# First layer of a four-layer attention chain: value projection behind the product of keys and transposed image

**Profile.** One profiled execution on the slowest core, in us unless ns is written; L12 is line 12 of the kernel. 1 busy time (PEld: TensorE's weight loads), 2 busy tenths in 40 slices (PEclk: granted clock), 3 DMA queues, 4 the chain that ended last, 5 costly groups with the idle time before them and its releaser, 6 DMA issues.

```text
span 206.4 us, 3350 instructions
## 1 busy us (share of the span) xinstructions
PE 194.5 (94%) x984; PEld 138.4 (67%) x988; DVE 148.3 (72%) x403; ACT 103.6 (50%) x281; POOL 46.5 (23%) x78
## 2 busy tenths in 40 slices
PE   6979999977998999999999999999999999999994
PEld 2658888864554666678677677666867766775582
DVE  0467878875344876886977977867788697796893
ACT  2234444433214515766586486456576658443740
POOL 0023222210000112262153052244226215111000
PEclk9999999999969999999999999979999999999999
DMA  5133334430000000000100010010010010000003
GB/s 176 54 102 102 102 108 123 121 146 0 2 0 2 3 0 0 0 0 3 42 10 0 3 51 0 0 51 0 0 51 2 2 44 10 0 19 34 0 0 105
DMA packets 5340, 7.56 MB, mean 37 GB/s; under 512 B 720, under 2 KB 3152, under 8 KB 5328
## 3 DMA queue, kind: packets, MB, share of 16 engines
q1 hardware_dynamic: 4896, 7.01, 10.6%
q10 hardware_dynamic: 432, 0.40, 0.6%
HBM read 5.32 MB, written 2.10 MB: 36 GB/s over the span
## 4 chain that ended last, share of the span: by engine, by line
PE 79%; issue 10%; DVE 7%; POOL 2%; ACT 1%; POOLq 0%; DVEq 0%
PE bank L575 7%; PE bank L556 6%; PE bank L519 6%; PE bank L376 5%; PE bank L368 5%; PE bank L464 4%; PE bank L538 4%; PE bank L453 4%; PE bank L386 3%; PE bank L488 3%; PE bank L512 3%; PE bank L407 3%; PE bank L495 3%; PE bank L549 3%; PE bank L541 3%
## 5 line engine op out<-in xcount | busy, mean ns | idle before, releaser
L1360 POOL TENSOR_TENSOR probs<-exp,rcp 128x256 f32<-128x256 f32 x25 | 15.5, 618 | 64.1 <-DVE rcp L1079 53.9
L376 PE MATMUL bank<-mats,x_slot 128*128 128x256 f32 x64 | 18.4, 436 | 1.1 <-DMA mats<-mats_dram 0.7
L368 PE MATMUL bank<-zeros 128*128 128x512 bf16 x58 | 17.5, 438 | 1.5 <-DVE zeros L907 1.2
L575 PE MATMUL bank<-probs_T,vals 128*128 128x256 f32 x64 | 16.9, 392 | 0.4 <-DVE vals L1163 0.3
L1342 POOL TENSOR_TENSOR keys<-exp,rcp 128x256 f32<-128x256 f32 x15 | 9.3, 638 | 34.6 <-DVE rcp L932 34.6
L1370 POOL TENSOR_TENSOR rstd<-var,minus_half 128x2 f32<-128x2 f32 x8 | 8.4, 1051 | 38.2 <-DVE var L1138 38.2
L556 PE MATMUL bank<-k,q 128*128 128x256 f32 x64 | 16.8, 390 | 0.1
L376 PEld LDWEIGHTS bank<-mats,x_slot 128*128 128x128 f32 x64 | 13.0, 216 | 5.3 <-DMA x_slot<-x 1.6
L795 ACT ACTIVATE exp<-bank,negmax 128x256 f32<-128x256 f32 x32 | 14.9, 470 | 3.2 <-DVE negmax L1074 3.0
L519 PE MATMUL bank<-probs_T,vals 128*128 128x256 f32 x64 | 16.3, 392 | 0.0
L821 ACT ACTIVATE exp<-bank,negmax 128x256 f32<-128x256 f32 x32 | 14.9, 477 | 2.0 <-DVE negmax L1167 1.5
(11 more groups left out here) (131 smaller groups left out, 434.4 us busy)
## 6 DMA issues: line engine op xcount, KB each, us to landing
x_slot<-x SPq DMA_DIRECT2D x16, 128.0 KB, 2.2
x_all<-x SPq DMA_DIRECT2D x8, 256.0 KB, 3.1
out<-out_all SPq DMA_DIRECT2D x7, 256.0 KB, 2.0
mats<-mats_dram SPq DMA_DIRECT2D x1, 704.0 KB, 4.8
mats<-mats_dram ACTq DMA_DIRECT2D x1, 256.0 KB, 4.4
out<-out_all SPq DMA_DIRECT2D x2, 128.0 KB, 1.8
mats<-mats_dram ACTq DMA_DIRECT2D x1, 128.0 KB, 3.8
vecs<-vecs_dram ACTq DMA_DIRECT2D x1, 8.0 KB, 4.7
```

Source lines behind the costliest of these rows:

```text
L368: pe.matmul(spare[:, :], zeros[:, 0:128], zeros[:, :], start=True, stop=True)
L376: mm = pe.matmul(KV0[e][:, j * 2 * C:(j + 1) * 2 * C], x_slot[:, e, j * 128:(j + 1) * 128], mat("kv0_T"), start=True, stop=True)
L575: mm = pe.matmul(on.attended[e][:, 0:N], vals3[:, e, m * C:(m + 1) * C], probs3_T[:, e, m * N:(m + 1) * N], start=(m == 0), stop=(m == CH ...
L1360: pool.tensor_tensor(probs[:, e, 0:N], exps[:, e, 0:N], rcp[:, n:n + 1].to_broadcast([128, N]), ALU.mult)
```

**Old kernel.**

| What | Number |
|---|---|
| timed runs, median (lowest, highest) | 205.57 us (205.15, 207.53) |
| span of the profiled execution | 206.4 us |
| TensorE (PE) busy | 194.5 us, 94% |
| VectorE (DVE) busy | 148.3 us, 72% |
| ScalarE (ACT) busy | 103.6 us, 50% |
| GpSimd (POOL) busy | 46.5 us, 23% |
| projection of the first stage, L376 | 18.4 us, 64 passes |
| keys on GpSimd, L1342 | 9.3 us, 15 instructions of 638 ns mean |

**Reference program.**

```python
q = proj(Wq)
k = proj(Wk)
v = proj(Wv)
k = jax.nn.softmax(k, axis=-2)
context = jnp.einsum('bhdn,bhen->bhde', k, v)
out = jnp.einsum('bhdn,bhde->bhen', q, context)
out = out.reshape(Bb, Cc, Hh, Ww)
out = jnp.einsum('oc,bchw->bohw', Wo, out)
y = out + x
mean = jnp.mean(y, axis=(0, 2, 3), keepdims=True)
var = jnp.var(y, axis=(0, 2, 3), keepdims=True)
```

**Change tried.** The value projection is linear, so Wv (x keysT) = (Wv x) keysT. The kernel after projects keys alone, multiplies the transposed image (xT, laid out on the host and loaded as a second input) with the keys, and applies Wv to this product of a pair. x and xT are loaded without waits, each to a place of its own. The head mask moves from VectorE to GpSimd, except for the last pair; it reads a copy that ScalarE makes of the bank. ScalarE's copies of values become copies of the new product and of the context. The order within a step changes on each engine, and the loop of the device is unrolled. mats comes in pieces of 64 and 320 KB in place of 128 and 256 KB.

```diff
 MAT_PARTS = [
-    [("kv0_T", 2 * C)],
-    [("o0_T", C), ("q0", C), ("ident", C), ("head_mask", C)],
+    [("k0_T", C)],
+    [("v0_T", C), ("head_mask", C), ("o0_T", C), ("q0", C), ("ident", C)],
...
-            with eng.Fori(3, NP) as f:
+            for f in range(3, NP):
                 step(f, f - 1, f - 2, f - 3)
...
# sync
+                sp.dma_start(x_all[:, e * N:(e + 1) * N], x_d[:, e * N:(e + 1) * N]).then_inc(x_in[0][e], 16)
+            for f in range(NP):
+                if f > 0:
+                    sp.dma_start(x_all[:, f * PN:(f + 1) * PN], x_d[:, f * PN:(f + 1) * PN]).then_inc(x_in[f][0], 16)
+                sp.dma_start(xT_all[:, f * PN:(f + 1) * PN], xT_d[:, f * PN:(f + 1) * PN]).then_inc(xT_in[f], 16)
...
# tensor
+            def project0(f, e, first):
...
+                if not first:
+                    pe.wait_ge(shifted0_ready, f * PI + e - 1)
                 for j in range(CH):
+                    mm = pe.matmul(K0[e][:, j * C:(j + 1) * C], x_all[:, f * PN + e * N + j * 128:f * PN + e * N + (j + 1) * 128],
+                                   mat("k0_T"), start=True, stop=True)
+                mm.then_inc(k0_done, 1)
...
+            def pixel_keys0(f):
+                pe.wait_ge(xT_in[f], 16)
                 for e in range(PI):
+                    pe.wait_ge(keys0_ready, f * PI + e + 1)
                     for j in range(CH):
+                        mm = pe.matmul(GRAM0[:, e * C:(e + 1) * C], xT_all[:, f * PN + (e * CH + j) * C:f * PN + (e * CH + j + 1) * C],
                                        keys0[:, e, j * HEADS:(j + 1) * HEADS, :],
                                        start=(j == 0), stop=(j == CH - 1))
+                mm.then_inc(gram0_done, 1)
+
+            def context0(f):
+                pe.wait_ge(gram0_ready, f + 1)
+                pe.matmul(CTX0[:, 0:PI * C], mat("v0_T"), gram0[:, :], start=True, stop=True).then_inc(ctx0_done, 1)
...
             def step0(f, c, m, s):
                 if f is not None:
                     for e in range(PI):
-                        kv0(f, e, first=(c is None))
+                        project0(f, e, first=(c is None))
+                if m is not None:
+                    context_o0(m)
+                if c is not None:
+                    pixel_keys0(c)
                 if m is not None:
                     mix0_T(m)
                 if c is not None:
+                    if m is None:
+                        pe.wait_ge(mats_in[1], 16)
                     context0(c)
                 if m is not None:
-                    residual0(m, last=(c is None))
-                if c is not None:
-                    if m is None:
-                        pe.wait_ge(mats_in[1], 16)
-                    context_o0(c)
+                    residual0(m, first=(s is None))
...
# scalar
             def step0(f, c, m, s):
+                if s is not None:
+                    y0_of(s, last=False)
+                if m is not None:
+                    ctx_o0_of(m)
                 if f is not None:
-                    for e in range(PI):
-                        exp0_of(f, e, first=(c is None))
-                        vals0_of(f, e, first=(c is None))
-                if f is not None and m is not None:
-                    y0_of(m, last=False)
-                if c is not None:
-                    ctx_o0_of(c)
-                if f is None:
-                    y0_of(m, last=(c is None))
+                    exp0_of(f, 0, first=(c is None))
+                if c is not None:
+                    gram0_of(c)
+                if f is not None:
+                    exp0_of(f, 1, first=(c is None))
+                    if c is not None:
+                        ctx0_all_of(c)
+                if f is None and c is None:
+                    y0_of(m, last=True)
...
# vector
             def step0(f, c, m, s):
                 if f is not None:
-                    negmax0_of(f, 0)
-                    shifted0_of(f, 0)
+                    for e in range(PI):
+                        negmax0_of(f, e)
+                        shifted0_of(f, e)
                 elif c is not None:
                     last_keys0_of(c, 1)
+                if s is not None:
+                    stats0_of(s, last=False)
                 if m is not None:
                     mix0_of(m)
                 if f is not None:
-                    negmax0_of(f, 1)
-                    shifted0_of(f, 1)
-                if c is not None:
-                    if m is None:
-                        dve.wait_ge(mats_in[1], 16)
-                    ctx0_of(c)
-                if s is not None:
-                    stats0_of(s, last=False)
-                if f is not None:
                     rcp0_of(f, first=(c is None))
...
# gpsimd
             def keys0_of(f, e, first):
                 pool.wait_ge(rcp0_ready, f + 1)
                 if not first:
-                    pool.wait_ge(ctx0_done, f)
+                    pool.wait_ge(gram0_done, f)
                 pool.tensor_tensor(keys0[:, e], exp0[:, e], rcp0[:, e, :].unsqueeze(2).to_broadcast([128, CH * HEADS, HD]),
                                    ALU.mult).then_inc(keys0_ready, 1)
 
+            def ctx0_of(f):
+                pool.wait_ge(ctx0_all_ready, f + 1)
+                pool.tensor_tensor(ctx0[:, :, :], ctx0_all[:, :, :], mat("head_mask").unsqueeze(1).to_broadcast([128, PI, C]),
+                                   ALU.mult).then_inc(ctx0_ready, 1)
+
             for e in range(PI):
                 keys0_of(0, e, first=True)
-            with pool.Fori(1, NP - 1) as f:
+            pool.wait_ge(mats_in[1], 16)
+            for f in range(1, NP - 1):
                 for e in range(PI):
                     keys0_of(f, e, first=False)
+                ctx0_of(f - 1)
             keys0_of(NP - 1, 0, first=False)
-
+            ctx0_of(NP - 2)
```

More of the change, by code:

```diff
@@ L66, in __init__, with conv_attention_chain @@
         self.attended = [score[0], values]
-def conv_attention_chain(nc, x_d, mats_d, vecs_d, out_d):
+def conv_attention_chain(nc, x_d, xT_d, mats_d, vecs_d, out_d):
     ctx = ExitStack()
@@ L119, in conv_attention_chain @@
         x_all = sb("x_all", 128, B * N)
-        x_slot = sb("x_slot", 128, PI, N)
         negmax0 = sb("negmax0", 128, PI, CH * HEADS)
@@ L126, in conv_attention_chain @@
         keys0 = sb("keys0", 128, PI, CH * HEADS, HD)
-        vals0 = sb("vals0", 128, PI, CH, C)
+        xT_all = sb("xT_all", 128, B * CH * C)
+        gram0 = sb("gram0", 128, PI * C)
+        ctx0_all = sb("ctx0_all", 128, PI, C)
         ctx0 = sb("ctx0", 128, PI, C)
@@ L187, in conv_attention_chain @@
         bank = [ctx.enter_context(nc.psum_tensor(f"bank{i}", [128, PN], F32)) for i in range(8)]
-        KV0, CTX0, CTX_O0, MIX0, Y0 = bank[0:2], bank[2], bank[3], bank[4], bank[5]
+        K0, GRAM0, CTX0, CTX_O0, MIX0, Y0 = bank[0:2], bank[2], bank[7], bank[3], bank[4], bank[5]
         PROJ1, VALS1, SCORE1 = bank[0], bank[1], bank[2]
@@ L199, in conv_attention_chain @@
         vecs_in = sem("vecs_in")
-        x_all_in = sem("x_all_in")
-        x_slot_in = [sem(f"x_slot_in{e}") for e in range(PI)]
+        x_in = [[sem(f"x_in{f}_{e}") for e in range(PI if f == 0 else 1)] for f in range(NP)]
+        xT_in = [sem(f"xT_in{f}") for f in range(NP)]
         stored = sem("stored")
-        kv0_done = sem("kv0_done")
+        k0_done = sem("k0_done")
+        gram0_done = sem("gram0_done")
         ctx0_done = sem("ctx0_done")
@@ L214, in conv_attention_chain @@
         keys0_ready = sem("keys0_ready")
-        vals0_ready = sem("vals0_ready")
+        gram0_ready = sem("gram0_ready")
+        ctx0_all_ready = sem("ctx0_all_ready")
         ctx0_ready = sem("ctx0_ready")
@@ L326, in _ @@
         def _(sp):
[L327 to L332, removed]
             for e in range(PI):
-                load_slot(0, e)
-            load_pair(0)
-            for e in range(PI):
[L338 to L348, removed]
+                sp.dma_start(x_all[:, e * N:(e + 1) * N], x_d[:, e * N:(e + 1) * N]).then_inc(x_in[0][e], 16)
[3 more added lines that the diff above has]
+                sp.dma_start(xT_all[:, f * PN:(f + 1) * PN], xT_d[:, f * PN:(f + 1) * PN]).then_inc(xT_in[f], 16)
             lo, hi = MAT_SPAN[2]
@@ L368, in keep_clock @@
                     pe.matmul(spare[:, :], zeros[:, 0:128], zeros[:, :], start=True, stop=True)
-            def kv0(f, e, first):
-                pe.wait_ge(x_slot_in[e], f * 16 + 16)
+            def project0(f, e, first):
+                if f == 0 or e == 0:
+                    pe.wait_ge(x_in[f][e], 16)
                 if not first:
-                    pe.wait_ge(vals0_ready, f * PI + e - 1)
+                    pe.wait_ge(shifted0_ready, f * PI + e - 1)
                 for j in range(CH):
[L376 to L383, removed]
+                    mm = pe.matmul(K0[e][:, j * C:(j + 1) * C], x_all[:, f * PN + e * N + j * 128:f * PN + e * N + (j + 1) * 128],
```

(84 more changed lines are left out.)

**Outcome.** The kernel now needs 2.7% more time.

| | before | after |
|---|---|---|
| timed median | 205.58 us (203.18 to 207.53) | 210.73 us (209.63 to 213.54) |
| span of the profiled execution | 206.4 us | 210.4 us |
| PE busy | 194.5 us, 94% | 193.1 us, 92% |
| first stage ends at, by the chain of waits | 49.76 us | 55.37 us |

The kernel is slower by 2.7%: the ratio, which leaves out runs over 1.5% above the fastest of their kernel (the profiled run of the kernel after, 213.54 us, is one), is 1.0274, with a 95% interval of 1.0207 to 1.0341. PE has less to do and ends later.

The account below looks back on a forecast made before the run. The prediction took a once-per-pair loop through GpSimd's mask, 5.60 us against 4.66, to bound the first stage: six pairs +5.6 us, tail about +1.9, start about -1.9, so 205.6 + 5.6 = 211.2 us, range 207.8 to 215.5.

Parts of the forecast that it names:

- The limit moves from TensorE to the loop: First stage: TensorE stops being the limit; a once-per-pair loop through GpSimd's mask takes 5.60 us against 4.66, six pairs +5.6 us.
- the handover behind the mask: Loop term between GpSimd's mask and TensorE's context_o0: 0.15 us, an estimate.
- the stretch from the start of mix0_T to the sums: Loop terms: 0.63 us from mix0_T's start to VectorE, the addition 0.42, a gap of 0.04.
- The work taken from TensorE brings nothing while the loop sets the pair: First stage: about 0.5 us less TensorE work per pair, some 3 us if TensorE stayed the limit, which it does not.
- The start: First projection, 3.78 us for both halves, at half the columns and x without reuse of slots: about -1.9 us.
- the sinking clock that the forecast feared: TensorE's clock sinks in its new waits, making the kernel slower than the forecast sum; no size or separate chance given.
- The tail: End of the first stage: one more copy, product and mask, about +1.9 us, an estimate.
- The other side: Mask early enough on GpSimd to leave the loop: pair about 4.1 us, kernel about 201; faster by over 2% had 0.06.

**Why the prediction was right, and where steps of it missed.**

**The main cause.** The change made the kernel slower because it put the head mask behind the next pair's keys on GpSimd, and so into a loop that runs once per pair: keys 1.20 us and mask 0.69 on GpSimd, context_o0 0.71, key product 0.91 and mix0_T on TensorE, mix0, sums and inverse on VectorE, and keys again. The loop takes 5.50 us in the trace of the changed kernel, and a pair took 4.66 before. With only the mask put ahead of the keys on GpSimd a pair takes 4.37 us and the kernel 207.35 us against 210.73; with the mask on VectorE, the rest of the change kept, 4.38 us and 203.73 us, 1.0% faster than before the change; with the mask done twice 6.18 us and 216.28 us.

**The limit moves from TensorE to the loop: right.** The forecast added up 5.60 us from durations of the kernel before, and 5.50 came. That its sum came so near is in part luck, as the errors of its terms cancel: the mask was put at 0.60 us and took 0.69, context_o0 at 0.51 and took 0.71, while the handover behind the mask was put at 0.15 and took 0.04, and the stretch from the start of mix0_T to the sums at 0.63 + 0.42 + 0.04 = 1.09, where 29.02 - 28.22 = 0.80 us lie between the end of the key product and the sums. For six pairs the forecast was 5.6 us, the traces show 33.54 - 28.08 = 5.46. The Trainium skill, page "GPSIMD Engine Reference", section "Engine selection", calls a two-input elementwise operation on GpSimd about twice as slow as on VectorE. The trace is near it, with 0.72 to 0.73 us by the timeline for the mask on GpSimd, and 0.41 to 0.42 on VectorE before the change. This difference of 0.3 us is not the cause: with the same slow instruction ahead of the keys a pair takes 4.37 us, as with the mask on VectorE.

**The work taken from TensorE brings nothing while the loop sets the pair: right.** TensorE's busy time fell from 194.5 to 193.1 us and the time rose. A rival was that the new copy and value product, which stand between the key product and the output, set the pair. Without them in the computation a pair still took 5.49 us and the kernel 212.06 us, so they lie beside the loop.

**The start: near in size, in part for another reason.** With the projection at half the columns and x loaded without reuse of slots, 1.9 us were forecast; the inverse of pair 1 ends 2.24 us earlier. All of it is gained by the end of the first pair's inverse, 10.83 - 8.40 = 2.43 us earlier: the first projection took 2.07 us in place of 3.78, and began at 3.85 us (3.93 to 4.39 in the other runs) in place of 4.58, once a first piece of mats of 64 KB in place of 128 was in, a gain that the forecast did not have. From there to the inverse of pair 1 nothing more came: 4.64 us, with the granted clock down at 0.50, against 4.45 before. With the mask on VectorE, where the clock stayed at 1.00, it was 3.88. So the sinking clock that the forecast feared did come, but in the start alone; the loop stood at 1.00.

**The tail: the step that missed.** The forecast put 1.9 us for one more copy, product and mask; 2.39 us were measured, and more than half of them for other reasons. Without value product and copy the tail took 8.79 us, as with them, so both are worth nothing there: by the chain, VectorE's addition runs beside the value product, and the output product waits for it anyway. The mask counts: done twice, it makes the tail 61.58 - 52.12 = 9.46 us, 0.67 more, and with the mask on VectorE the tail is 45.94 - 38.16 = 7.78 us, 1.01 less. That leaves 7.78 - 6.40 = 1.38 us over the kernel before. The chain shows where it may lie, though no run took it apart: it goes on through context_o0 and key product, and through the output product of pair 6 and ScalarE's copy of that output, 0.60 us, which now stands ahead of the last copy of ctx_o in ScalarE's order and stood behind it before. That the stage still came out 5.61 us longer, with 5.6 forecast, is luck: the start and the loop gave back what the tail lost. The timed medians differ by 5.15 us.

**The other side: named, but with too low a floor.** The forecast gave the mask off the loop a pair of 4.1 us, TensorE's own work, and 201 us in all. With the mask on VectorE a pair takes 4.38 us and the kernel 203.73. TensorE's work does not follow without a gap there: mix0_T is done at 27.97 us, VectorE adds to it until 28.43, and the output product begins at 28.58. Only the value product stands in these 0.61 us, and the chain books it with 0.70 us, where mix0_T of the same size has 0.43. That difference, 0.27 us, is about what the forecast missed; no run tests it.

**What to carry to other kernels.**

Before an operation is moved to an engine with free time, look at what stands ahead of it in that engine's order and what stands behind its result in the next engine's: in a pipeline where each engine works strictly in order, a short operation behind a late one becomes a term of a loop that runs once per step. Such a loop can be added up blind from the profile before, and it is found after by a chain that returns to the same line at a fixed distance while no engine is full. Doubling the suspected instruction and reordering it, one run each, settles whether it is in the loop.

**What the runs showed of the hardware.**

x and its second layout, loaded without waits, came at far over the rate of before: 406 to 422 GB/s between 10 and 16 us, where the kernel before moved 16 to 162 in the same stretches of 2 us. They were in by 18 us, and no later wait on them shows.

The granted clock of TensorE fell to 0.50, the lower level of 1.2 GHz, between 9 and 10 us in the profile of the changed kernel, after TensorE had waited 1.42 us for the first keys, and stood there until about 16 us; the first key product took 1.96 us there, and 1.06 later. The Trainium skill, page "TensorE: Matmul & The Clock Gate", section "What's actually happening", has the same two levels, with the clock released by activity. The trace agrees on the levels: its rows stand at 0.50 or 1.00, or hold a change between them; no run tests what releases it. With the mask put first on GpSimd the clock was at 0.50 from 12 to 14 us; with the mask on VectorE it stayed at 1.00, though TensorE waited 1.33 us at the same place, and the first key product took 1.20 us. From this the loss at the start is estimated at 1.2 us: 1.96 - 1.20 on the key product, and 5.98 - 5.50 on the first turn of the loop.

The recorded clock does not show every slow stretch. With the mask done twice it stands at 1.00 over the whole stage, yet the first two key products took 2.05 and 1.91 us, as long as at 0.50 elsewhere, and the first turn of the loop 7.91 us where the later ones took 6.18. In the kernel before the first projection took 3.78 us at a recorded 1.00, and later ones 1.99. Why stays open.

The loop of 5.50 us stood at 1.00, with TensorE waiting in each pair: between 20 and 50 us the clock was 1.00 throughout, and a projection took 1.05 us in it, as with the mask on VectorE. With the value product left out a turn took 5.49 us in a run of 210.66 us. So the slow loop is not a matter of the clock.
